# The first fold level of GpSimd in four instructions of 512 columns in place of one of 2048, in a recommendation tower

## The chip, the cores and the metric

The kernel runs on one core of a Trainium2 chip. Its time is the device time of one execution in microseconds (us); for a kernel it is the median of its runs. Five engines work side by side and meet at semaphores: TensorE (PE, with its weight loads PEld), VectorE (DVE), ScalarE (ACT), GpSimd (POOL) and SyncE (SP), which here only issues DMAs.

## The reference

For each of 1024 samples 32 rows of 32 numbers are looked up in 32 tables. Two layers of a compressed interaction network follow, then three dense layers. Cut to what matters:

```python
e = jnp.stack([tbl_0[ids[:, 0]], ..., tbl_31[ids[:, 31]]], axis=1)      # 1024 x 32 fields x 32
# twice: outer product over the fields, then a filter, then relu
z = jnp.einsum('bhd,bmd->bhmd', x0, prev).reshape(b, h * m, d)
cur = jax.nn.relu(jnp.einsum('bpd,pn->bnd', z, W[0]))                    # 128 maps
# W is 1024 x 128 in the first layer and 4096 x 128 in the second
z = jnp.sum(jnp.concatenate(outs, axis=1), axis=-1)                      # 256 numbers a sample
h = jnp.concatenate([z, dense_ctx], axis=1)
h = jnp.maximum(h @ W_top1 + b_top1, 0.0)
h = jnp.maximum(h @ W_top2 + b_top2, 0.0)
y = h @ W_top3
```

All is float32.

## The kernel before

A **batch tile** is 128 samples; there are eight. A **group** (G, 64 of them, eight per batch tile) is one batch tile with four of the 32 positions d, so 512 columns (sample, position). Groups are worked one after the other, and each engine runs its own list of instructions for a group, in the order in which the code writes them.

**First layer.** SyncE spreads the 32 fields of a group over partitions through memory (`repeated`, `pairs`), VectorE multiplies them in two instructions, of 3 x 512 and 2 x 512 columns (`make_pairs`, L479), and TensorE contracts the five blocks into `maps_sum` (`contract`, L587). ScalarE and VectorE split the result into a high and a low part (L395, L483), and VectorE adds it to a running sum (L492). This is done one group ahead, in between the steps of the second layer: the pairs after steps 0 and 1, the contraction's blocks after steps 2, 3, 4, 4 and 5.

**Second layer.** A group has eight steps (`STEPS`), and two **duos** of two positions each: steps 0 to 3 are duo 0, steps 4 to 7 duo 1. In a step TensorE makes four banks of 512 columns, each of three matmuls (`fill`, L610 to L612): two for ScalarE, two for VectorE. ScalarE scales its two banks by the fields, eight instructions of 128 columns, and writes them side by side into `scaled[:, duo]` (L413). VectorE multiplies its two banks by the fields and adds them into the first 128 columns of the same buffer, eight instructions in a chain (L530). After four steps `scaled[:, duo]` holds 2 x 2048 columns that have to be added up to 2 x 128.

**The fold.** That sum is GpSimd's (`fold_duo`, L301). It waits for ScalarE's and VectorE's last write to the duo, and halves the columns in three levels in place (L311: from 2 x 2048 to 2 x 1024, 2 x 512 and 2 x 256), then writes the last sum of 2 x 128 to `total` (L317). Each level waits for the one before at the semaphore `folded`. Two engines wait for `folded`: ScalarE before it writes into a duo's buffer again, in the next group (L403), and VectorE before it adds `total` to a running sum (`pool_total`, L500, after step 4 of the next group). The buffer is double, one per duo, so a duo's fold has the time of the other duo's four steps.

**The gathers.** GpSimd also issues the gathers of the next batch tile's rows (L297, one per field). `batch_tile` puts them behind the folds: of the 16 folds of a batch tile, the first eight are followed by 2, 3, 3, 3, 2, 3, 3, 3 gathers, the next three by none, and the last five by 2 each. The last batch tile has no gathers, and the one before it only the first 22.

The page of the profile names TensorE's operands by their tensors: `inner` are the banks of the second layer, `filter_full` in VectorE's rows is `pooled1_wide`, the running sum of L500, which shares its memory with a filter.

## Time and profile before

| | |
|---|---|
| median of 3 runs | 1886.84 us (1886.75 to 1888.93) |
| profiled execution | 1888.55 us, of which span 1886.5 us |
| granted TensorE clock, share of full speed | 0.998 |
| TensorE busy | 1779.4 us, 94% |
| VectorE busy | 1709.2 us, 91% |
| GpSimd busy | 1567.6 us, 83% |
| ScalarE busy | 1211.7 us, 64% |
| GpSimd: first three fold levels (L311) | 384 instructions, 1222.1 us |
| VectorE: pairs (L479) | 131 instructions, 322.8 us |
| VectorE: pool_total (L500) | 64 instructions, 214.6 us |
| GpSimd: gathers (L297, `gathered`) | 224 instructions, 214.2 us |

Busy is the time in which an engine had an instruction in work, waits inside an instruction included. The span runs from the first instruction to the last; the execution's own time has 2.05 us around it. The chain of waits is the list of what ended last, followed back from the end; an engine with a high share of busy time that is not in this chain costs nothing.

### The profile page before, as it was taken

What the parts mean: (1) busy time and instruction counts of PE and PEld (TensorE: products, weight loads), DVE (VectorE), ACT (ScalarE), POOL (GpSimd) and SP (SyncE); (2) the same over time, 40 slices, a digit from 0 to 9 for tenths busy, and PEclk for the clock granted to TensorE, in tenths of its full rate; (3) what the DMA queues carried; (4) which work ended last, traced back from release to release, by engine and by line L of the source; (5) the groups of instructions that cost most, each with busy time, mean ns of one, the idle gap of its engine ahead of it and who ended that gap; (6) DMA issues with size and microseconds to landing.
All of it is one profiled execution on the core that took longest, in us unless ns stands there. A gap on an engine that the chain in (4) does not pass through costs nothing.

```text
span 1886.5 us, 33784 instructions
## 1 busy us (share of the span) xinstructions
PE 1779.4 (94%) x6952; PEld 1292.0 (68%) x6952; DVE 1709.2 (91%) x4440; ACT 1211.7 (64%) x4368; POOL 1567.6 (83%) x782
## 2 busy tenths in 40 slices
PE   0699999999999999999999999999999999999998
PEld 0377677777776777767777777777777677777763
DVE  3399999999999999999999999999999999999992
ACT  1266676666666667666766666666676667667761
POOL 7299888997998989998889979899899987777771
PEclk9999999999999999999999999999999999999999
DMA  3212212213221211222121122113112221111100
GB/s 93 79 58 67 63 51 64 64 47 67 66 56 49 75 52 50 64 64 57 56 67 57 48 72 61 52 55 76 54 51 64 64 57 56 64 53 49 58 1 0
DMA packets 107088, 108.51 MB, mean 58 GB/s; under 512 B 40745, under 2 KB 62761, under 8 KB 107066
## 3 DMA queue, kind: packets, MB, share of 16 engines
q1 hardware_dynamic: 98873, 104.07, 17.6%
q0 software_dynamic: 8192, 4.21, 2.5%
q8 instruction: 6, 0.10, 0.0%
q14 instruction: 17, 0.13, 0.0%
HBM read 96.18 MB, written 8.39 MB: 55 GB/s over the span
## 4 chain that ended last, share of the span: by engine, by line
PE 72%; DVE 9%; POOL 9%; issue 5%; ACT 3%; DMA 2%; SPq 1%; DVEq 0%; POOLq 0%; ACTq 0%
PE inner L612 19%; PE inner L610 19%; PE inner L611 19%; PE maps_sum L587 13%; DVE pairs L479 6%; POOL scaled L311 5%; ACT scaled L413 3%; DVE scaled L530 3%; PE inner L669 2%; POOL embedded L297 2%; POOL gathered L297 1%; DMA pairs<-wrapped_fields 1%; DMA wrapped_fields<-early_t 1%; POOL total L317 0%; DMA embedded<-gathered 0%
## 5 line engine op out<-in xcount | busy, mean ns | idle before, releaser
L413 ACT ACTIVATE scaled<-inner,fields 128x128 f32<-128x128 f32 x4096 | 1115.0, 383 | 517.5 <-PE inner L612 504.3
L311 POOL TENSOR_TENSOR scaled<-scaled 128x2048 f32<-128x2048 f32 (+2 forms) x384 | 1222.1, 3183 | 200.2 <-DVE scaled L530 154.9
L530 DVE SCALAR_TENSOR_TENSOR scaled<-inner,fields,scaled 128x128 f32<-128x128 f32 x4096 | 1102.2, 339 | 83.2 <-ACT scaled L413 71.3
L610 PE MATMUL inner<-filter_high,maps_low 128*128 128x512 f32 x2048 | 916.0, 447 | 5.8 <-DVE scaled L530 4.1
L612 PE MATMUL inner<-filter_high,maps_high 128*128 128x512 f32 x2048 | 808.6, 395 | 0.0
L611 PE MATMUL inner<-filter_low,maps_high 128*128 128x512 f32 x2048 | 808.0, 395 | 0.0
L610 PEld LDWEIGHTS inner<-filter_high,maps_low 128*128 128x128 f32 x2048 | 384.8, 188 | 154.8 <-issue 33.0
L611 PEld LDWEIGHTS inner<-filter_low,maps_high 128*128 128x128 f32 x2048 | 385.1, 188 | 138.8 <-issue 60.1
L612 PEld LDWEIGHTS inner<-filter_high,maps_high 128*128 128x128 f32 x2048 | 384.2, 188 | 93.3
L587 PE MATMUL maps_sum<-pairs,filter_sum 128*128 128x512 f32 x640 | 327.5, 610 | 43.7 <-DVE pairs L479 43.7
L479 DVE TENSOR_TENSOR pairs<-pairs,repeated 128x1024 f32<-128x1024 f32 (+2 forms) x131 | 322.8, 2465 | 46.4 <-DMA pairs<-wrapped_fields 46.4
L297 POOL DMA_INDIRECT gathered<-in_tbl,ids_now x224 | 214.2, 956 | 58.9 <-issue 44.0
L500 DVE SCALAR_TENSOR_TENSOR filter_full<-total,filter_full 128x512 f32 (+1 forms) x64 | 214.6, 3353 | 2.9 <-POOL total L317 2.9
L587 PEld LDWEIGHTS maps_sum<-pairs,filter_sum 128*128 128x128 f32 x640 | 116.3, 190 | 121.9 <-DVE pairs L479 60.8
L317 POOL TENSOR_TENSOR total<-scaled 128x256 f32<-128x256 f32 x128 | 94.5, 738 | 10.0
L395 ACT ACTIVATE maps_high<-maps_sum 128x512 fp32r<-128x512 f32 x64 | 38.4, 600 | 70.8 <-PE maps_sum L587 70.8
L577 PE MATMUL turned<-identity,early 128*128 128x128 f32 x64 | 17.7, 276 | 50.5 <-ACT early L382 50.5
L483 DVE SCALAR_TENSOR_TENSOR maps_low<-maps_sum,maps_high 128x512 fp32r<-128x512 f32 x64 | 43.2, 675 | 3.9 <-ACT maps_high L395 3.9
L577 PEld LDWEIGHTS turned<-identity,early 128*128 128x128 f32 x64 | 9.0, 140 | 53.5 <-issue 49.9
L382 ACT ACTIVATE early<-embedded 128x128 f32 (+1 forms) x64 | 22.8, 356 | 35.3 <-DMA embedded<-in_tbl,ids_now 35.3
L492 DVE SCALAR_TENSOR_TENSOR pooled_wide<-maps_sum,pooled_wide 128x512 f32 (+1 forms) x64 | 43.4, 678 | 0.0
L297 POOL DMA_INDIRECT embedded<-in_tbl,ids_now x32 | 34.7, 1086 | 9.7 <-issue 9.4
(39 smaller groups left out, 166.6 us busy)
## 6 DMA issues: line engine op xcount, KB each, us to landing
pairs<-wrapped_fields SPq DMA_DIRECT2D x256, 256.0 KB
repeated<-wrapped_fields SPq DMA_DIRECT2D x64, 256.0 KB
wrapped_fields<-early_t SPq DMA_DIRECT2D x128, 64.0 KB, 1.6
pairs<-wrapped_fields SPq DMA_DIRECT2D x64, 64.0 KB, 11.9
gathered<-in_tbl,ids_now POOLq DMA_INDIRECT x224, 3.7
embedded<-gathered SPq DMA_DIRECT2D x7, 512.0 KB, 7.2
embedded<-in_tbl,ids_now POOLq DMA_INDIRECT x32, 2.5
top<-in_W_top SPq DMA_DIRECT2D x2, 256.0 KB, 3.1
```

The costliest lines, as they stand in the source:

```text
L297: pool.indirect_dma_start(landing[:, f, 0:WIDTH], None, tables[f][:, :], bass.IndirectOffsetOnAxis(ap=ids_now[:, f:f + 1], axis=0)).then_i ...
L311: nc.gpsimd.tensor_tensor(tiles[:, :, 0:width], tiles[:, :, 0:width], tiles[:, :, width:2 * width], ALU.add).then_inc(folded, 1)
L317: nc.gpsimd.tensor_tensor(here, tiles[:, :, 0:MAPS], tiles[:, :, MAPS:2 * MAPS], ALU.add).then_inc(folded, 1)
L413: last = nc.scalar.activation(scaled[:, duo, a, at:at + MAPS], s_banks[a][:, c * MAPS:(c + 1) * MAPS], ACT.Copy, scale=fields[:, par, j, i ...
L479: nc.vector.tensor_tensor(blocks, blocks, again, ALU.mult).then_inc(pairs_ready, 1)
L492: nc.vector.scalar_tensor_tensor(out=acc, in0=maps_sum[:, :], scalar=0.0, in1=acc, op0=ALU.max, op1=ALU.add).then_inc(pooled0_added, 1)
L500: nc.vector.scalar_tensor_tensor(out=acc, in0=total[:, par, :], scalar=0.0, in1=acc, op0=ALU.max, op1=ALU.add).then_inc(pooled1_added, 1)
L530: nc.vector.scalar_tensor_tensor(out=acc, in0=v_banks[step % 2 * 2 + a][:, c * MAPS:(c + 1) * MAPS], scalar=fields[:, par, duo * 2 + a, h: ...
L587: nc.tensor.matmul(maps_sum[:, :], filter0_sum[:, t, :], pairs[:, par, t, :], start=(t == 0), stop=(t == FULL)).then_inc(block_contracted, 1)
L610: nc.tensor.matmul(y[:, :], low, filter1_high[:, cols], start=True, stop=False)
L611: nc.tensor.matmul(y[:, :], high, filter1_low[:, cols], start=False, stop=False)
L612: nc.tensor.matmul(y[:, :], high, filter1_high[:, cols], start=False, stop=True).then_inc(inner_ready, 1)
```

## The change

The first level of the fold, one addition of 2 x 1024 columns, is written as four additions of 512 columns: the low half of both positions, then the high half. They touch different columns, and nothing is waited for between them; the second level waits for all four. The other levels, their waits and sizes stay. `FOLDS`, the number of increments of `folded` per fold, goes from 4 to 7, and with it what ScalarE and VectorE wait for.

```diff
-FOLDS = 4
+FOLDS = 7
...
-                for n, width in enumerate((1024, 512, 256)):
-                    if n:
-                        pool.wait_ge(folded, before + n)
+                for half in range(2):
+                    for a in range(2):
+                        low = slice(half * 512, (half + 1) * 512)
+                        high = slice(1024 + half * 512, 1024 + (half + 1) * 512)
+                        nc.gpsimd.tensor_tensor(tiles[:, a, low], tiles[:, a, low], tiles[:, a, high],
+                                                ALU.add).then_inc(folded, 1)
+                for n, width in enumerate((512, 256)):
+                    pool.wait_ge(folded, before + 4 + n)
                     nc.gpsimd.tensor_tensor(tiles[:, :, 0:width], tiles[:, :, 0:width], tiles[:, :, width:2 * width],
                                             ALU.add).then_inc(folded, 1)
-                pool.wait_ge(folded, before + 3)
+                pool.wait_ge(folded, before + 6)
```

GpSimd's list of instructions, at the first fold of the program, before:

```order
15 L311 TENSOR_TENSOR scaled<-scaled 128x2x1024 [waits chain_added,fill_scaled]
16 L311 TENSOR_TENSOR scaled<-scaled 128x2x512 [waits folded]
17 L311 TENSOR_TENSOR scaled<-scaled 128x2x256 [waits folded]
18 L317 TENSOR_TENSOR total<-scaled 128x256 [waits folded]
19 L297 DMA gathered<-in_tbl,ids_now 128x32 x2
```

The same place in the changed kernel:

```order
15 L312 TENSOR_TENSOR scaled<-scaled 128x512 [waits chain_added,fill_scaled]
16 L312 TENSOR_TENSOR scaled<-scaled 128x512 x3
17 L316 TENSOR_TENSOR scaled<-scaled 128x2x512 [waits folded]
18 L316 TENSOR_TENSOR scaled<-scaled 128x2x256 [waits folded]
19 L322 TENSOR_TENSOR total<-scaled 128x256 [waits folded]
20 L297 DMA gathered<-in_tbl,ids_now 128x32 x2
```

One row with waits has become one with waits and three without any; what stands before and behind it is the same, and so on all other engines.

## Rows read from the trace of the kernel before

**Rows 1.** The chain of waits in order of time, whole span: start us, us, what.

```profile
93.79 1.72 PE maps_sum L587 x4
...
1800.59 1.72 PE maps_sum L587 x4
```

**Rows 2.** The chain of waits, 896 to 1010 us.

```profile
923.52 1.72 PE maps_sum L587 x4
...
950.45 1.72 PE maps_sum L587 x4
```

**Rows 3.** The chain of waits, 340 to 460 us.

```profile
341.19 1.72 PE maps_sum L587 x4
...
357.30 4.68 DVE pairs L479
...
369.61 1.72 PE maps_sum L587 x4
...
453.56 1.72 PE maps_sum L587 x4
```

**Rows 4.** Timeline of GpSimd, 340 to 400: start, us, engine, line, operation.

```profile
366.52 0.74 POOL L317 TENSOR_TENSOR total<-scaled 128x256 f32<-128x256 f32 x1
...
370.87 8.81 POOL L311 TENSOR_TENSOR scaled<-scaled 128x2048 f32<-128x2048 f32 x3
```

**Rows 5.** Timeline of GpSimd, one fold of duo 1.

```profile
936.59 4.62 POOL L311 TENSOR_TENSOR scaled<-scaled 128x2048 f32<-128x2048 f32 x1 [1.00 <-DVE scaled L530]
...
941.28 3.79 POOL L311 TENSOR_TENSOR scaled<-scaled 128x1024 f32<-128x1024 f32 x1
...
945.15 2.15 POOL L311 TENSOR_TENSOR scaled<-scaled 128x512 f32<-128x512 f32 x1
947.38 0.74 POOL L317 TENSOR_TENSOR total<-scaled 128x256 f32<-128x256 f32 x1
```

**Rows 6.** Timeline of VectorE and TensorE beside that fold; L500's group by shape.

```profile
939.60 3.22 DVE L479 TENSOR_TENSOR pairs<-pairs,repeated 128x1536 f32<-128x1536 f32 x1
...
942.88 1.13 PE L587 MATMUL maps_sum<-pairs,filter_sum 128*128 128x512 f32 x2
...
L500 DVE SCALAR_TENSOR_TENSOR filter_full<-total,filter_full 128x512 f32 x60 | 205.6, 3427 | 0.0
```

**Rows 7.** Timeline of GpSimd, levels with no VectorE instruction of two SBUF inputs beside.

```profile
98.40 2.39 POOL L311 TENSOR_TENSOR scaled<-scaled 128x1024 f32<-128x1024 f32 x1
...
588.00 1.29 POOL L311 TENSOR_TENSOR scaled<-scaled 128x512 f32<-128x512 f32 x1
```

**Rows 8.** Timeline of GpSimd, neighbours without a wait between them.

```profile
0.32 0.10 POOL L692 MEMSET const-float32-0.0<- 128x1 f32 x1 [0.32 <-issue]
0.35 0.10 POOL L692 MEMSET const-float32-1.0<- 128x1 f32 x1
...
905.36 0.73 POOL L317 TENSOR_TENSOR total<-scaled 128x256 f32<-128x256 f32 x1
906.03 0.20 POOL L292 COPY ids_now<-ids_all 128x32 int32 x1
```

**Rows 9.** Timeline where a fold ends and ScalarE and TensorE reach its buffer.

```profile
948.39 2.17 ACT L413 ACTIVATE scaled<-inner,fields 128x128 f32<-128x128 f32 x8 [1.16 <-PE inner L612]
...
950.48 4.58 POOL L311 TENSOR_TENSOR scaled<-scaled 128x2048 f32<-128x2048 f32 x1
...
952.70 0.40 PE L610 MATMUL inner<-filter_high,maps_low 128*128 128x512 f32 x1
...
932.49 0.74 POOL L317 TENSOR_TENSOR total<-scaled 128x256 f32<-128x256 f32 x1
...
935.22 2.18 ACT L413 ACTIVATE scaled<-inner,fields 128x128 f32<-128x128 f32 x8 [0.62 <-PE inner L612]
...
937.82 0.40 PE L610 MATMUL inner<-filter_high,maps_low 128*128 128x512 f32 x1
...
590.21 4.12 ACT L413 ACTIVATE scaled<-inner,fields 128x128 f32<-128x128 f32 x15 [5.39 <-POOL total L317]
```

## Prediction

> **What bounds the kernel now.** I read the page's busy shares first, then the chain of waits in order of time, then the timeline of GpSimd, VectorE and TensorE around one group, because the shares decide nothing here: TensorE is busy 94%, VectorE 91%, GpSimd 83%.
>
> The chain in order of time gives the length of a group, since it shows the two middle blocks of the contraction (maps_sum, L587 x4) once per group. From 93.79 to 1800.59 there are 62 groups [rows 1], 27.53 us each. Where nothing else is in the chain a group takes 26.93 us [rows 2], and its rows are TensorE alone. So the floor is 26.93 us a group, and 62 x (27.53 - 26.93) = 37 us of the span is excess over it. That is all that this change could give back; start and tail it doesn't touch.
>
> The excess lies in particular groups. In one batch tile the first of four such groups takes 28.42 us (341.19 to 369.61) and the four together 112.37 (to 453.56) [rows 3], 4.65 over four floors. In each of them the chain leaves TensorE for VectorE's pairs multiplication (L479) and comes back when it ends. These are the groups in which GpSimd has two or three gathers behind every fold: its total (L317) ends at 367.26, three gathers follow, and the next fold starts at 370.87, 3.61 us later without a pause, so a gather costs 1.20 us [rows 4]. The fold of duo 1 takes 11.53 us in all (936.59 to 948.12) [rows 5], that of duo 0 8.81 + 0.08 + 0.74 = 9.63 [rows 4]. With six gathers that is 9.63 + 11.53 + 7.22 = 28.4, the period of these groups: GpSimd is full, it falls behind, and drags TensorE with it.
>
> How it drags is in the lengths. The pairs multiplication starts at 939.60 and ends at 942.82, 1.61 us after GpSimd's first level (936.59 + 4.62 = 941.21); pool_total (L500) takes 3.43 us on average for 512 columns [rows 5, 6]. The other way round the second level of the fold takes 3.79 us where it takes 2.39 alone, the third 2.15 against a clean 1.29 [rows 5, 7]. So a VectorE instruction with two SBUF inputs and a GpSimd addition exclude each other, instruction by instruction. In the group at the floor TensorE's contraction starts at 942.88, 0.06 after the pairs; when GpSimd's fold starts later, the pairs end later (4.68 us long at 357.30) and TensorE stands [rows 3, 6]. The Trainium skill, page "SBUF — State Buffer", section "Who interferes with whom", says the same: a VectorE instruction with two SBUF inputs and a GpSimd one that reads SBUF take turns, each for a whole instruction.
>
> **The change, part by part.** Per fold (128 folds) one addition of 2048 columns goes and four of 512 come. They need nothing of each other, so nothing stands between them but the queue. Levels two and three, total and gathers stay, with their waits. Three costs or gains:
>
> 1. Fixed cost of the three more instructions. A 512-column addition alone takes 1.29 us, and the 2048 one 4.62 or 4.58: four alone make 5.16. Between instructions that wait for each other the gap is 0.08 (947.38 against 945.15 + 2.15) [rows 5, 7, 9]. Without a wait there is one neighbour in the trace: total ends at 906.09 and the copy of ids starts at 906.03, 0.06 before [rows 8]. I take that: 4 x 1.29 - 3 x 0.06 = 4.98, which is 0.38 more than 4.60. Upper bound: the gap of waiting instructions, 5.16 + 0.24 = 5.40, +0.80. Lower bound: the four one-column fills at the start begin 0.03 apart while each takes 0.10 [rows 8]; then 3 x (1.29 - 0.07) + 1.29 = 4.95, hardly less; but if also the start of a piece hides under the piece before, only the columns count and the cost is 0. I take the copy's row, because it follows an addition.
>
> 2. VectorE waits for one piece of 1.29 us at most in place of the rest of 4.6. Its pairs request comes at 939.60, 3.01 after the fold's start, so it enters behind the third piece, at about 936.59 + 3 x 1.23 = 940.3, and ends near 941.9, 0.9 earlier than now. In a group with late gathers it ends by 939.60 + 1.2 + 1.6 = 942.4 after the same clock, before the contraction's 942.88 however late GpSimd is. The tie that makes the present excess is cut. At the floor itself it gives TensorE next to nothing, since the chain there is TensorE alone; the 0.06 above, on the 36 groups outside the full ones, bounds it at 2 us, and I take 2.
>
> 3. GpSimd's own stall stays. VectorE's three two-input instructions per group still fall into folds. One that enters between two pieces costs the overlap of 0.06 and the gap of 0.08 too, some 0.14 more than now, once in each fold.
>
> Together a fold takes 0.52 us more: 10.15 and 12.05. GpSimd's work is then the bound by another way: ScalarE may not refill a duo's buffer until it is folded (L403). Room for that: the fold of duo 1 ends at 948.12, ScalarE begins at 948.39 with TensorE's result (not the fold) as releaser, and ends its second bank at 950.56; TensorE wants that bank at 952.70 [rows 5, 9]. That leaves 2.14 us and a part of the 0.27, about 2.0 to 2.3. For duo 0: fold end 933.23, ScalarE 935.22 to 937.40, TensorE at 937.82: 1.87 + 0.42 = 2.3 [rows 9].
>
> The sum over one batch tile. From the fold of its first duo to that of the ninth there are 5 folds of duo 0, 4 of duo 1 and 22 gathers: 5 x 10.15 + 4 x 12.05 + 22 x 1.20 = 125.4. TensorE gives four groups, 107.7, plus from the first start (about 15.8 after ScalarE's group start, as the fold at 950.48 stands 15.26 after 935.22 [rows 9], plus some lag from the two-gather groups ahead, which need 22.2 + 4.8 = 27.0, just the floor) to the ninth fold's last allowed end, 0.3 after the next group's start (933.23 stands 1.99 before 935.22, and the room is 2.3): 107.7 + 27.2 - 15.8 = 119.1. TensorE must stand for 125.4 - 119.1 = 6.3 in place of 4.65: +1.65. The three duos without gathers then let GpSimd catch up. Seven of the eight batch tiles have gathers: five like this one, +8; the first and the third have other losses already (in the third ScalarE waits once, for 5.39 us, for a late fold [rows 9]), +2 together. Less the 2 of part 2: +8 us.
>
> The profiled execution took 1888.55 us, 2.05 outside the span of 1886.5; with +8 it would be 1896.6. The median shown is 1886.84, 1.7 below that execution, so the forecast as a median is 1886.84 + 8 = 1895 us. Its own range, with the fixed cost between 0.2 and 0.6 a fold: nine folds per tile and seven tiles, 63 x 0.2 = 12.6 either way, 1882 to 1908.
>
> **The rivals.** *The pieces are nearly free.* If the start of each hides (cost 0 to 0.2 a fold), the tile needs 9 x 0.3 = 2.7 us less than above, TensorE stands 3.6 instead of 4.65: 7 x -1.05 - 2 = -9 us, 1878; with cost 0 and no extra at a VectorE entry, 9 x 0.52 less, 1.6 a tile: -23, 1864. For it: the fills at 0.03 spacing, and the whole lag that is now passed on at once gets 2 us of room. Against it: the copy's row, and each doubling of columns costs 1.10 (1.29 to 2.39), so 0.19 us of 1.29 is fixed.
>
> *The lock isn't handed over between pieces.* Nothing separates them, so the next piece may already stand in line when VectorE asks, and VectorE waits for all four, 4.98 in place of 4.60. Then pairs end 0.38 later at the floor (36 groups, 0.38 each, since the contraction starts the moment they end) and GpSimd's full groups keep their tie at two longer folds (28 groups, 0.76): 14 + 21 = +35, 1922. Every handover in this trace was at an instruction that waited for its predecessor, so no row excludes this. The Trainium skill, page "GPSIMD Engine Reference", section "Instruction dispatch", speaks for it: a GpSimd core begins the next instruction as soon as its own share of the last is done, with no barrier between. No run here shows what VectorE gets in such a seam.
>
> *Costs and room cancel.* With +0.35 a fold the tile stands 125.4 - 9 x 0.17 - 119.1 = 4.8, as now: 1886.
>
> **How the numbers follow.** A measurement of this kernel can tell about 0.2%, 3.8 us, from no change. Forecast (pieces cost, lock handed over): 0.40, slower. Lock not handed over: 0.18, slower. Cancel: 0.18, same. Pieces nearly free: 0.24, faster. So slower 0.58, same 0.18, faster 0.24. The range takes the forecast's own, most of the faster case and the other slower one up to its value: 1874 to 1920.
>
> **What would show it.** Right if: four rows of about 1.29 us start some 1.23 apart; the first level spans 4.9 to 5.1 us where no VectorE instruction enters; pairs of 1536 columns take under 2.9 us everywhere; L500 falls from 3.43 to under 2; ScalarE's waits on the fold (L317) grow from one to several per batch tile, and the chain of waits goes through GpSimd in the gathering groups with pairs gone from it. Wrong if the pieces start under 1.15 us apart (then faster), or if pairs and L500 are as long as now (the lock stays), or if the full groups are slower with no ScalarE wait on the fold.

## The result and the profile after

The changed kernel takes 1922.24 us, the median of four runs (1920.40 to 1922.98); the kernel before, timed beside it, 1887.17 (1886.75 to 1888.93). The ratio is 1.0183, with a 95% interval of 1.0165 to 1.02. It is 35 us slower. The forecast was 1895, in a range from 1874 to 1920: the sign came out as forecast, the size is over four times as large and the time lies outside the range.

The page of the changed kernel (line engine op out<-in xcount | busy us, mean ns of one | idle time just before them, what ended most of it). By the inserted lines L311 has become L312 for the pieces and L316 for the other two levels, and every later line is 5 higher (L413 is L418, L479 is L484, L500 is L505, L530 is L535, L587 is L592):

```profile
span 1918.3 us, 34168 instructions
...
PE 1791.3 (93%) x6952; PEld 1299.4 (68%) x6952; DVE 1677.8 (87%) x4440; ACT 1208.3 (63%) x4368; POOL 1628.4 (85%) x1166
...
L312 POOL TENSOR_TENSOR scaled<-scaled 128x512 f32<-128x512 f32 x512 | 721.6, 1444 | 151.4 <-DVE scaled L535 128.0
```

ScalarE is busy as before, TensorE 12 us more, VectorE even 31 us less (1677.8 in place of 1709.2), and GpSimd has 61 us more. Nothing in these totals is 35 us of lost time; it has to be looked for in the periods, as ahead of the prediction. Three groups by shape, pool_total and the two pairs multiplications (L505 and L484 after; below them the pairs before, L479; pool_total before is in [rows 6]):

```profile
L505 DVE SCALAR_TENSOR_TENSOR filter_full<-total,filter_full 128x512 f32 x60 | 189.4, 3156 | 0.0
L484 DVE TENSOR_TENSOR pairs<-pairs,repeated 128x1536 f32<-128x1536 f32 x63 | 181.0, 2873 | 1.3 <-DMA pairs<-wrapped_fields 1.3
L484 DVE TENSOR_TENSOR pairs<-pairs,repeated 128x1024 f32<-128x1024 f32 x63 | 124.0, 1968 | 0.0
...
L479 DVE TENSOR_TENSOR pairs<-pairs,repeated 128x1536 f32<-128x1536 f32 x63 | 232.5, 3691 | 2.3 <-DMA pairs<-wrapped_fields 2.3
...
L479 DVE TENSOR_TENSOR pairs<-pairs,repeated 128x1024 f32<-128x1024 f32 x63 | 86.9, 1380 | 0.0
```

The multiplication of 1536 columns fell from 3.69 us on average to 2.87, pool_total only from 3.43 to 3.16, and the change had been expected to take it under 2. The second multiplication, of 1024 columns, even rose from 1.38 to 1.97, so a part of VectorE's wait only moved there. And the waits between engines (engine line <- waited for: us in total, times, longest us):

```profile
ACT scaled L418 <- POOL total L322: 93.2, 40, 6.5
...
PE maps_sum L592 <- DVE pairs L484: 46.3, 18, 11.0
PEld inner L615 <- DVE scaled L535: 41.2, 47, 2.7
```

ScalarE now waits 40 times for a fold to end, where before it waited once [rows 9]. TensorE still waits for the pairs, and new are its waits for VectorE's chain (41.2 us in the weight loads, 6.2 before).

The chain of waits gives the groups' lengths (start us, us, what; the first and the last row answer to [rows 1], the stretch between to [rows 3]):

```profile
93.84 1.72 PE maps_sum L592 x4
...
343.22 1.72 PE maps_sum L592 x4
...
362.05 5.03 DVE pairs L484
374.71 1.72 PE maps_sum L592 x4
401.45 1.72 PE maps_sum L592 x4
419.94 5.02 DVE pairs L484
434.01 1.72 PE maps_sum L592 x4
...
460.98 1.72 PE maps_sum L592 x4
...
1832.93 1.72 PE maps_sum L592 x4
```

From 93.84 to 1832.93 are 62 groups, 28.05 us each in place of 27.53: the excess over the floor of 26.93 has grown from 37 to 69 us, and these 32 us are the whole change of the span. (From here on "excess" is this: the 62 groups' time less 62 x 26.93.) The batch tile that took 112.37 us for four groups [rows 3] shows another pattern: 31.49, 26.74 and 32.56 us. One group of two runs at the floor, and the other pays for both, with a pairs multiplication of 5.0 us in the chain. By the prediction such a length was to be gone everywhere. Counted over all batch tiles, 30 of the 32 us lie in such groups, those with two or three gathers behind each fold; the others are about as long as before.

How it comes about is in the timelines around that 5.02 (start us, us, engine, line, operation; rows that belong together are merged by the view, x4 is four instructions). GpSimd, then VectorE:

```profile
417.35 0.94 POOL L297 DMA_INDIRECT gathered<-in_tbl,ids_now  x1 [0.30 <-issue]
418.30 5.02 POOL L312 TENSOR_TENSOR scaled<-scaled 128x512 f32<-128x512 f32 x4
423.40 6.00 POOL L316 TENSOR_TENSOR scaled<-scaled 128x1024 f32<-128x1024 f32 x2
...
419.93 5.02 DVE L484 TENSOR_TENSOR pairs<-pairs,repeated 128x1536 f32<-128x1536 f32 x1
```

VectorE asks for the lock that it shares with GpSimd at 419.93, in the second piece. The four pieces end at 423.32 and none of them is stretched; the multiplication ends at 424.95, 1.63 us later, which is its own length. It has waited for all four pieces: VectorE got in at none of the three seams. The next fold but one, in the same kernel:

```profile
447.07 1.30 POOL L312 TENSOR_TENSOR scaled<-scaled 128x512 f32<-128x512 f32 x1 [3.21 <-DVE scaled L535]
448.32 1.30 POOL L312 TENSOR_TENSOR scaled<-scaled 128x512 f32<-128x512 f32 x1
...
450.83 2.81 POOL L312 TENSOR_TENSOR scaled<-scaled 128x512 f32<-128x512 f32 x1
...
450.08 2.42 DVE L484 TENSOR_TENSOR pairs<-pairs,repeated 128x1536 f32<-128x1536 f32 x1
```

Here it asks in the third piece (the second ends at 449.62), takes 2.42 us, and the fourth piece takes 2.81 in place of 1.29: VectorE got in at the next seam, as the prediction had it. What differs is what stands ahead of the fold: a gather that ends 0.01 us before, or an idle 3.21 us. I sorted all requests of the pairs and of pool_total that fall into a first level by that. In folds that start 0.01 or 0.02 us behind a gather, 60 of 61 waited for all four pieces; in folds that start after a gap of 0.10 us or more, all 60 got in at the next seam.

One thing more comes behind this 5.02: TensorE's clock falls. TensorE in stretches (us, busy us and matmuls, granted clock as a share, DMA share, GB/s) and its first matmuls after the stall:

```profile
422.50:425.00 2.50, 0.05 (x1) 0.92 0.19 52
425.00:426.00 1.00, 1.00 (x1) 0.50 0.00 0
...
427.00:428.00 1.00, 1.00 (x4) 0.50 0.25 98
428.00:430.00 2.00, 2.00 (x10) 1.00 0.27 95
...
425.00 2.07 PE L592 MATMUL maps_sum<-pairs,filter_sum 128*128 128x512 f32 x2 [2.46 <-DVE pairs L484]
...
367.13 1.13 PE L592 MATMUL maps_sum<-pairs,filter_sum 128*128 128x512 f32 x2 [2.41 <-DVE pairs L484]
```

The last row is the same place two groups earlier. The kernel before, at the pairs multiplication of 4.68 us [rows 3]:

```profile
362.00:364.00 2.00, 1.97 (x7) 1.00 0.14 38
...
362.03 1.13 PE L587 MATMUL maps_sum<-pairs,filter_sum 128*128 128x512 f32 x2 [1.40 <-DVE pairs L479]
```

There, after 1.40 us of standing, the clock stays at 1.00, and the two matmuls take 1.13 us. At 425.00, after 2.46 us, it is at 0.50, the level of 1.2 GHz, until about 428.1, and they take 2.07. TensorE then works 3.1 us at half speed and loses 1.5. But at 367.13, after 2.41 us, they take 1.13 as before. Within its 62 groups the changed kernel stands 14 times for about 2.3 to 2.5 us; the clock falls at seven of these places, for 3.4 us each, and what separates the seven from the others no run here shows. The kernel before has no such drop between its groups. Seven times 1.5, some 10 us, is what TensorE lost by it; how much of that reached the kernel's time is taken up behind the experiments.

### The profile page after: what moved, and what is told of

The parts are those of the page before. It is cut to its first block, busy times and chain, and to the rows that moved or that the text cites. A ratio compares the mean times of both kernels' runs of the same rounds, so it can differ in the third digit from the quotient of the medians.

```text
span 1918.3 us, 34168 instructions
## 1 busy us (share of the span) xinstructions
PE 1791.3 (93%) x6952; PEld 1299.4 (68%) x6952; DVE 1677.8 (87%) x4440; ACT 1208.3 (63%) x4368; POOL 1628.4 (85%) x1166
## 4 chain that ended last, share of the span: by engine, by line
PE 74%; DVE 9%; POOL 8%; issue 6%; DMA 1%; ACT 1%; DVEq 0%; SPq 0%; POOLq 0%; ACTq 0%
PE inner L615 20%; PE inner L617 20%; PE inner L616 20%; PE maps_sum L592 13%; DVE scaled L535 5%; DVE pairs L484 4%; POOL scaled L312 3%; POOL scaled L316 2%; PE inner L674 2%; POOL embedded L297 2%; POOL gathered L297 1%; DMA pairs<-wrapped_fields 1%; ACT scaled L418 1%; PE turned L582 0%; POOL total L322 0%
## 5 line engine op out<-in xcount | busy, mean ns | idle before, releaser
L418 ACT ACTIVATE scaled<-inner,fields 128x128 f32<-128x128 f32 x4096 | 1111.9, 382 | 551.8 <-PE inner L617 452.4
L535 DVE SCALAR_TENSOR_TENSOR scaled<-inner,fields,scaled 128x128 f32<-128x128 f32 x4096 | 1101.6, 340 | 146.8 <-ACT scaled L418 117.0
L615 PE MATMUL inner<-filter_high,maps_low 128*128 128x512 f32 x2048 | 925.8, 452 | 23.1 <-DVE scaled L535 21.2
L312 POOL TENSOR_TENSOR scaled<-scaled 128x512 f32<-128x512 f32 x512 | 721.6, 1444 | 151.4 <-DVE scaled L535 128.0
L316 POOL TENSOR_TENSOR scaled<-scaled 128x1024 f32<-128x1024 f32 (+1 forms) x256 | 561.2, 2192 | 20.1
L592 PE MATMUL maps_sum<-pairs,filter_sum 128*128 128x512 f32 x640 | 327.7, 611 | 46.3 <-DVE pairs L484 46.3
L484 DVE TENSOR_TENSOR pairs<-pairs,repeated 128x1024 f32<-128x1024 f32 (+2 forms) x131 | 308.3, 2354 | 45.5 <-DMA pairs<-wrapped_fields 45.5
L505 DVE SCALAR_TENSOR_TENSOR filter_full<-total,filter_full 128x512 f32 (+1 forms) x64 | 196.7, 3074 | 3.4 <-POOL total L322 3.4
L592 PEld LDWEIGHTS maps_sum<-pairs,filter_sum 128*128 128x128 f32 x640 | 121.3, 192 | 110.3 <-DVE pairs L484 46.6
```

The lines of the kernel that those rows point to most:

```text
L312: nc.gpsimd.tensor_tensor(tiles[:, a, low], tiles[:, a, low], tiles[:, a, high], ALU.add).then_inc(folded, 1)
L316: nc.gpsimd.tensor_tensor(tiles[:, :, 0:width], tiles[:, :, 0:width], tiles[:, :, width:2 * width], ALU.add).then_inc(folded, 1)
L418: last = nc.scalar.activation(scaled[:, duo, a, at:at + MAPS], s_banks[a][:, c * MAPS:(c + 1) * MAPS], ACT.Copy, scale=fields[:, par, j, i ...
L484: nc.vector.tensor_tensor(blocks, blocks, again, ALU.mult).then_inc(pairs_ready, 1)
L505: nc.vector.scalar_tensor_tensor(out=acc, in0=total[:, par, :], scalar=0.0, in1=acc, op0=ALU.max, op1=ALU.add).then_inc(pooled1_added, 1)
L535: nc.vector.scalar_tensor_tensor(out=acc, in0=v_banks[step % 2 * 2 + a][:, c * MAPS:(c + 1) * MAPS], scalar=fields[:, par, duo * 2 + a, h: ...
```

## The experiments

The theory with which I went on, theory A in the expectations: *the missing handover.* The pieces cost what was forecast, and the loss beyond it comes from the seams behind gathers, where VectorE now waits for all four. The rival, theory B: *the load.* GpSimd is simply full, each added us of fold costs several us of time, and what VectorE waits for matters little.

**A wait before each piece.** Each of the four pieces waits for the one before, as the levels of the kernel before do, so that the lock can be passed on at each.

```diff
                         low = slice(half * 512, (half + 1) * 512)
                         high = slice(1024 + half * 512, 1024 + (half + 1) * 512)
+                        if half or a:
+                            pool.wait_ge(folded, before + half * 2 + a)
```

> The changed kernel, but each of the four pieces waits for the one before it. Theory A (seams): behind a gather the lock does not pass to VectorE between pieces that wait for nothing, and that is most of the 35 us lost; a wait at each seam brings the handover back in every fold. Then no pairs instruction of 1536 columns takes over 3.0 us (in the changed kernel about 15 take 5.0), L500 stays under 2.2 us, and although each fold is 0.4 us longer than in the changed kernel the time does not grow by the 26 us that this costs: 1910 to 1930. Theory B (load): the fixed cost of the pieces on a full GpSimd is the whole loss, 0.4 us a fold made +35; then another 0.4 a fold gives about 1950 whatever VectorE's waits are.

Measured: 1930.17 us (1928.75 to 1931.93), ratio 1.0227 (1.021 to 1.0245). The timeline of GpSimd for the pieces of one fold, the groups by shape and the waits of this kernel (L314 are its pieces, L486 the pairs, L507 pool_total, L420 ScalarE's step):

```profile
363.26 7.70 POOL L314 TENSOR_TENSOR scaled<-scaled 128x512 f32<-128x512 f32 x4
...
L486 DVE TENSOR_TENSOR pairs<-pairs,repeated 128x1536 f32<-128x1536 f32 x63 | 134.2, 2130 | 3.0 <-DMA pairs<-wrapped_fields 3.0
...
L507 DVE SCALAR_TENSOR_TENSOR filter_full<-total,filter_full 128x512 f32 x60 | 66.7, 1112 | 0.0
...
ACT scaled L420 <- POOL total L324: 222.3, 82, 6.4
PEld inner L617 <- ACT scaled L420: 147.4, 295, 3.5
```

With a wait at every seam VectorE gets in everywhere, behind gathers too: pool_total takes 1.11 us on average, a third of before, and the longest pairs multiplication 2.74. The seams are 0.08 us wide, and the folds take 10.43 and 12.32 us. And the kernel is the slowest so far. What had been VectorE's waits has become ScalarE's: 222 us of waiting for folds, passed on to TensorE. TensorE's clock falls only twice between the groups, for 3.4 us. The time is at the upper end of what theory A had said, and 20 us under the 1950 of theory B. So the number does not speak against the handover: two folds are 0.65 us longer than in the change, the next run prices that at some 17 us, and the kernel lost 8 against the change. What it does show is that handing the lock over everywhere does not make up for the longer folds.

**The load alone.** The kernel before, whole first level, with one extra addition of 96 columns (on a scratch tile) in each fold, which the total waits for: GpSimd gets the length of the change and none of its seams.

```diff
...
+                nc.gpsimd.tensor_tensor(idle[:, 0:96], idle[:, 0:96], idle[:, 96:192], ALU.add).then_inc(folded, 1)
+                pool.wait_ge(folded, before + 4)
```

> The kernel before, first level whole, with one more small addition of 96 columns on spare memory in every fold (about 0.40 us and a wait of 0.08, 0.48 a fold). It prices GpSimd's load alone, with VectorE's waits left as they were. Theory A: the 28 full groups are tied to GpSimd's pace, 2 x 0.48 each: +27, 1914, and pairs stay at 3.2 to 4.7 us. Theory B: load is the whole loss, 0.48 against the changed kernel's 0.40 to 0.5: 1922 to 1930. Only if load hardly matters would it stay under 1900.

Measured: 1913.15 us (1912.49 to 1913.58), ratio 1.0135 (1.0118 to 1.0152). The addition, one group by shape, and ScalarE's waits for a fold:

```profile
L316 POOL TENSOR_TENSOR idle<-idle 128x96 f32<-128x96 f32 x128 | 49.9, 390 | 10.0
...
L483 DVE TENSOR_TENSOR pairs<-pairs,repeated 128x1536 f32<-128x1536 f32 x63 | 238.3, 3782 | 0.8 <-DMA pairs<-wrapped_fields 0.8
...
ACT scaled L417 <- POOL total L321: 109.0, 77, 6.1
```

The folds take 10.09 and 12.00 us here, 22.09 for both; the change has 10.03 + 12.07 = 22.10, the kernel before 21.15. So 0.94 us more per two folds costs 25 us, about 27 us of time for each us. This is the time that theory A had given (1914), and under theory B's 1922 to 1930. The excess grows from 37 to 61 us, 24 of the change's 32. The clock falls five times between the groups. The change has the same length and loses 9 us more, although its pairs multiplications are 0.9 us shorter on average than here: length alone explains most of the loss, and not all.

**A waited instruction between gather and pieces.** An addition of one column ahead of each fold, and the first piece waits for it. No fold then starts right behind a gather, and the seams themselves stay without waits.

```diff
+                nc.gpsimd.tensor_tensor(mark[:, 0:1], mark[:, 0:1], mark[:, 1:2], ALU.add).then_inc(aligned, 1)
+                pool.wait_ge(aligned, G * DUOS + duo + 1)
...
                 for half in range(2):
```

> The changed kernel, and ahead of each fold, behind the gathers, one addition of a single column whose end the fold waits for, so that all of GpSimd is idle when the first piece starts. Cost about 0.3 us a fold. Theory A in its narrow form (what spoils the seams is that the fold starts right behind a gather, on cores that are not in step): the third or second piece is the long one in every fold, no pairs instruction of 1536 columns over 2.9 us, L500 under 2.1 us, time 1900 to 1920. If only the missing wait at the seams matters and not the gather, pairs stay at 5.0 us in a dozen groups and the time is 1935 or more. Theory B: 0.3 a fold more: 1940 or more.

Measured: 1941.14 us (1940.16 to 1942.57), ratio 1.0284 (1.0267 to 1.0301): 21 us above theory A's 1900 to 1920, and within theory B's 1940 or more. GpSimd and VectorE at the place that answers to the 5.02 above:

```profile
421.59 0.21 POOL L309 TENSOR_TENSOR mark<-mark 128x1 f32<-128x1 f32 x1
422.04 7.55 POOL L317 TENSOR_TENSOR scaled<-scaled 128x512 f32<-128x512 f32 x4 [0.24 <-DVE scaled L540]
...
422.68 2.26 DVE L489 TENSOR_TENSOR pairs<-pairs,repeated 128x1536 f32<-128x1536 f32 x1
```

The mechanism is as supposed: all 129 requests that fall into a first level get in at the next seam, behind gathers too. What decides is thus what stands directly ahead of the row of pieces, not the seam. But the mark and its gap cost 0.45 us a fold, and that outweighs it. Two kernels that hand the lock over everywhere are slower than the change, both with longer folds, and a kernel with the change's length and none of its seams has most of its loss: the length is the main cause, and the missing handover is not.

**Two pieces instead of four.** The first level in two additions of 1024 columns, no waits between.

```diff
...
+                for a in range(2):
+                    nc.gpsimd.tensor_tensor(tiles[:, a, 0:1024], tiles[:, a, 0:1024], tiles[:, a, 1024:2048],
+                                            ALU.add).then_inc(folded, 1)
...
```

> The first level in two instructions of 1024 columns (one per position), nothing waited for between them: one seam in place of three, 2 x 2.39 - 0.05 = 4.73 against 4.60. Theory A (seams spoilt behind gathers, plus load): the fold pair grows by about 0.5 us with the stall at the seam; load at the 25 us per us of fold pair that the run with a small extra addition gave makes +8 to +13, and pairs behind a gather still take 4.7 to 5 us: 1895 to 1905. Theory B (only the number of instructions counts): a third of the changed kernel's loss, 1899. If two pieces are as slow as four (1915 or more), the seams and not the instructions cost the time.

Measured: 1898.80 us (1898.17 to 1902.09), ratio 1.0061 (1.0045 to 1.0078), which both theories had allowed, so it does not decide between them. Folds of 9.76 and 11.67 us: 0.28 more for both than before, for 11 us.

**Pieces in some folds only.** The two halves of the change apart: four pieces only in the 41 folds that have no gather ahead, and, in the second kernel, only in the 87 others. The choice is made when the program is built (`whole` says which folds keep the one addition; the second kernel negates it).

```diff
...
+                if whole(bt, g * DUOS + duo):
+                    nc.gpsimd.tensor_tensor(tiles[:, :, 0:1024], tiles[:, :, 0:1024], tiles[:, :, 1024:2048],
+                                            ALU.add).then_inc(folded, 4)
+                for half in range(0 if whole(bt, g * DUOS + duo) else 2):
-                for half in range(2):
```

> Only the 41 folds that have no gather ahead of them (three of each batch tile with gathers, the last tile and the end of the one before) are done in four pieces, the other 87 in one instruction. Both theories: no loss, since these folds have room and hand the lock over: 1882 to 1889, L500 near 1 us in the last tile. Over 1895 would say that something else in the four pieces costs time.

Measured: 1882.69 us (1881.11 to 1884.59, ten runs), ratio 0.9974 (0.9965 to 0.9984), as expected.

> The other part of the change: four pieces only in the 87 folds with gathers ahead of them, the 41 others whole. The 41 alone gained 5.5 us. If the two parts add up, this is 35 + 5 us above the kernel before: 1924 to 1930. If instead the short waits in the free folds only make up for lag that the other 87 cause, or the 41 cannot gain beside them, it is 1915 to 1924.

Measured: 1921.20 us (1921.07 to 1921.57), ratio 1.0176 (1.0159 to 1.0193). This is in the second of the two ranges that the expectation had. The whole loss is in the folds that have gathers ahead; 61 of these 87 start without a pause, which is where GpSimd has no time to spare and where VectorE doesn't get in. Both conditions lie in the same folds, so this pair does not part them. In the others the change gains: the excess falls from 37 to 33 us, and the kernel is faster by 5 us, just above what can be told. The two don't add up to the change (33 - 5 is 28, not 35). The halves meet in the same batch tile; how the 7 us arise was not looked into.

**Gathers spread over ten folds.** If GpSimd's being full is the cause, then taking away the fullness should show it. `REST_DUOS` says over how many folds of a batch tile its 22 gathers are laid; 8 made it two or three behind each. The first of two kernels is the one before, the second the changed one.

```diff
-REST_DUOS, FIRST_EARLY = 8, 11
+REST_DUOS, FIRST_EARLY = 10, 11
```

> The kernel before (first level whole), with the first 22 gathers of a batch tile behind its first ten folds (2, 2, 2, 2, 3, 2, 2, 2, 2, 3) in place of its first eight (2, 3, 3, 3, 2, 3, 3, 3). What both theories say of the kernel before is that its 37 us over the floor come from GpSimd being full in the three-gather groups. With 4 or 5 gathers a group GpSimd needs 26.0 to 27.2 us against the floor of 26.93: most of the 37 us should go: 1850 to 1862. If it stays above 1875, the pairs' wait for GpSimd's first level costs TensorE time for another reason than GpSimd's load.

Measured: 1912.64 us (1911.23 to 1916.06), ratio 1.0136 (1.0119 to 1.0153), a clear miss.

> The changed kernel with the same spread gathers. Its fold pair takes 22.1 us, with 4 gathers 26.9, with 5 28.1: just full. If the loss of the change is load in the full groups (fixed cost of the pieces, 18 us of the 32) and VectorE's 5 us waits there (14 us), the change should now cost far less than 35 us: 5 to 15 us over the run with spread gathers and a whole first level, 1858 to 1875. If the four pieces cost time in every group, the distance stays at 30 us or more.

Measured: 1944.68 us (1944.11 to 1945.61), ratio 1.0301 (1.0284 to 1.0318), a miss too. Why shows in the chain of the first kernel, and in the waits for the pairs' transfer:

```profile
463.13 12.38 DMA pairs<-wrapped_fields
...
DVE pairs L479 <- DMA pairs<-wrapped_fields: 91.0, 12, 37.7
```

All groups run at the floor (26.9 to 27.2 us), the full ones too, except one in each of the seven batch tiles, which takes 33 to 36, and one of 32.7 in the third, which is long in the kernel before too. In the seven VectorE waits for a transfer (12 such waits, seven more than without the change of this number). The gathers now end one fold before the next batch tile's rows are needed, and SyncE's copy of 512 KB to `embedded` follows them; that this copy delays the pairs' transfer is how I read it, not tested by itself. The spreading worked, and hit something else. The distance between the two kernels is 32 us, which the expectation had put down to pieces that cost time in every group. The groups' lengths say otherwise: most run at 26.7 to 27.4 us in the second kernel too. In five batch tiles one group takes 31.6 to 31.9 us where the first kernel has 27.2, and the group that waits for the transfer is up to 2 us longer in most.

**Gathers over nine folds.** One fold more of distance for that copy.

```diff
-REST_DUOS, FIRST_EARLY = 8, 11
+REST_DUOS, FIRST_EARLY = 9, 11
```

> The kernel before with the first 22 gathers of a batch tile behind its first nine folds (2, 2, 3, 2, 3, 2, 3, 2, 3), no group with six. Behind ten folds every group but one per batch tile ran at the floor of 26.93 us, and that one stood 6 to 9 us because the copy of the gathered rows came too late; one fold earlier is 13 us of room. Load reading: GpSimd needs 9.63 + 11.53 + 5 x 1.20 = 27.2 us in a group with five gathers, so each of four groups loses 0.2 to 0.3 in place of 4.7 per batch tile, and no stall for the copy: 1887.5 - 7 x 3.6 = 1862, 1856 to 1868. If the copy still comes too late, 1885 or more, with one period over 30 us per batch tile.

Measured: 1858.77 us (1857.76 to 1859.64), ratio 0.9846 (0.9829 to 0.9862), as expected (1856 to 1868) and the fastest of all kernels here, 28 us ahead of the kernel before. Its chain in the batch tile of [rows 3], and GpSimd there:

```profile
336.96 1.72 PE maps_sum L587 x4
353.06 3.43 DVE pairs L479
364.11 1.72 PE maps_sum L587 x4
...
391.23 1.72 PE maps_sum L587 x4
...
363.18 0.94 POOL L297 DMA_INDIRECT gathered<-in_tbl,ids_now  x1 [0.30 <-issue]
364.14 8.78 POOL L311 TENSOR_TENSOR scaled<-scaled 128x2048 f32<-128x2048 f32 x3
```

The groups take 27.15 us in place of 28.42. With five gathers per group GpSimd needs 9.63 + 11.53 + 5 x 1.20 = 27.2 us, so the period is still GpSimd's, and of the 37 us excess 8 are left.

> The changed kernel with the same nine. Fold pair 22.1 us, with five gathers 28.1: GpSimd is over full by 1.2 us a group, less the room of about 2 us once. Load reading: 3 to 5 us a batch tile, plus some of VectorE's long waits behind gathers: 20 to 35 us above the whole level with nine, 1882 to 1897, since what the change costs is its load wherever GpSimd is full. If the three-gather groups alone made the loss, it is within 10 us of the other.

The changed kernel with the same spread: 1898.39 us (1895.46 to 1900.24), ratio 1.005 (1.0033 to 1.0067), 1 us above what was expected. The four pieces cost 40 us on this base, where load was expected to make it 20 to 35: five gathers and 22.10 us of folds are 28.1 us, and groups that had all but fitted no longer do. The 28 full groups at 28.1 in place of 27.15 us are some 27 of the 40; the first of them in a batch tile takes 30.3 us in most, and why was not looked into. VectorE waits for all four pieces in 62 of 71 requests behind gathers.

> Nine as above, and four pieces only in the folds without gathers ahead (two of each batch tile, the last tile and the end of the one before). With the old gathers the pieces in the free folds gained 5 us, because the pairs beside them ended sooner while GpSimd was late. With GpSimd no longer late there is little to gain: 0 to 3 us below the whole level with nine. If it is slower than that one, the pieces cost even in a fold with room.

Four pieces in the folds without gathers ahead, with the same spread: 1860.89 us (1860.12 to 1862.27), ratio 0.9855 (0.9839 to 0.9872). That is 2 us above the whole first level with nine, too little to tell, where 0 to 3 below was expected. The 5 us that this gave on the old base are not to be had here. The whole first level with nine folds of gathers stays the best.

## Why the prediction was right and wrong

**Cost of the pieces: right.** The seam has -0.04 to -0.06 us (forecast -0.06), the first level 5.02 where nothing enters it (4.98), the folds 10.03 and 12.07 us (10.15 and 12.05). The copy's row [rows 8] was the right neighbour to take.

**VectorE waits for one piece at most: wrong.** This was step 2, and it was put as true of every place. It holds for the 60 requests in folds that had a gap ahead of them and for one of 61 in folds right behind a gather, and those are the ones in the full groups. It was right that the lock can be handed over at a seam without a wait, and wrong that it always is. Two of the signs that the prediction had named failed by it: in 14 of 63 groups the pairs take 4.0 us or more (up to 5.33) where under 2.9 was forecast for all, and pool_total takes 3.16 where under 2 was forecast. The prediction said that the tie which makes the excess is cut. It was cut and tied again at four pieces, 0.4 us longer than before.

The rows on which this turned were there: GpSimd's first level stands 0.02 behind a gather in the full groups, and 3.61 us of gathers without a pause were in [rows 4]. But nothing before showed what a seam without a wait does, and this the prediction had said.

**The sum over a batch tile: its form was right, two of its terms were not.** The sum can be read off every trace: the distance from ScalarE's start of the tile's first group to the first fold, GpSimd's stretch from there to the end of the ninth fold, the distance from that end to ScalarE's next group start, less five floors, 134.65 us. In the changed kernel, for the batch tile used above (GpSimd's first and last row, ScalarE's two):

```profile
318.06 1.31 POOL L312 TENSOR_TENSOR scaled<-scaled 128x512 f32<-128x512 f32 x1
...
443.11 0.74 POOL L322 TENSOR_TENSOR total<-scaled 128x256 f32<-128x256 f32 x1
...
300.82 2.17 ACT L418 ACTIVATE scaled<-inner,fields 128x128 f32<-128x128 f32 x8 [0.67 <-PE inner L617]
...
445.70 2.17 ACT L418 ACTIVATE scaled<-inner,fields 128x128 f32<-128x128 f32 x8 [0.63 <-PE inner L617]
```

That is 318.06 - 300.82 = 17.24, 443.85 - 318.06 = 125.79, 445.70 - 443.85 = 1.85: 10.23 us of standing. The last column is the mean of the seven batch tiles with gathers:

| us | to the first fold | GpSimd, nine folds and 22 gathers | to ScalarE's next start | TensorE stands | mean of seven |
|---|---|---|---|---|---|
| forecast | 15.8 | 125.4 | -0.3 | 6.3 | |
| before | 15.34 | 122.40 | 0.81 | 3.90 | 4.42 |
| load alone | 15.86 | 125.55 | 1.49 | 8.25 | 7.83 |
| the change | 17.24 | 125.79 | 1.85 | 10.23 | 9.74 |
| a wait before each piece | 16.75 | 127.91 | 0.29 | 10.31 | 10.67 |
| the mark ahead | 17.27 | 129.36 | 0.29 | 12.27 | 12.22 |
| before, nine folds | 15.32 | 117.95 | 2.07 | 0.70 | 0.89 |

The middle term, GpSimd's work, was forecast within 0.4 us. The mis-sized ones are the two at the ends, 1.4 and 2.2 us, which the prediction had as one, the 119.1 us that TensorE allows. *The start:* the groups with two gathers a fold ahead of the full ones need 22.10 + 4.8 = 26.9 us, which the prediction called "just the floor" with "some lag". The lag isn't small, 1.9 us more than in the kernel before (17.24 against 15.34), and nothing works it off before the full ones begin. *The end:* the room of 2.0 to 2.3 us was counted as if TensorE could let ScalarE start after it. Where GpSimd sets everything (the two kernels with 0.29) ScalarE starts 0.29 after the fold, never before it. In the change it is 1.85, and there it goes with the clock: in the three batch tiles without a drop the distance is 0.4 and TensorE stands 7.1 to 8.8 us, in the four with one or two it is 1.85 to 2.03 and 10.2 to 13.1 us. That the one makes the other is not shown; with the load alone a batch tile with a drop has 0.29.

**The gain from the cut tie: not there.** By the prediction's own rows the same sum for the kernel before gives 5 x 9.63 + 4 x 11.53 + 22 x 1.20 = 120.7, less 119.1, so 1.6 us of standing, where the trace showed 4.65 (3.90 by the table's distances). The forecast set its 6.3 against these 4.65. So it priced the longer folds at 9 x 0.52 = 4.7 us a batch tile and took some 3 off again, 21 us over seven tiles, for the tie that would be cut. This is most of why a load of 33 us came out as 8. No run shows any of that gain. In the kernel with a wait before each piece the lock is handed over everywhere; GpSimd's stretch is 5.5 us longer there than in the kernel before (127.91 against 122.40), and TensorE stands 6.4 us more. So what the kernel before stood came from GpSimd's load, and the pairs in its chain were where that came out: nine folds of gathers, which leave the lock as it was, took 29 of the 37 us of excess away.

**The clock: not in the prediction at all.** Its sum took a us of standing as a us of time. What were two stalls (groups of 28.42 and 27.77 us) has become one (26.74 and 32.56; with the load alone 26.94 and 30.96), and at about half of the long ones the clock falls. The 10 us that TensorE loses by it in the change are the most that the clock can have cost. How much did reach the time is open, and the executions of a single kernel say that it can be next to nothing. The kernel with pieces only behind gathers took 1921.07 to 1921.57 us in four executions, at granted clocks of 0.996, 0.996, 0.990 and 0.988; between the ends of that row lie, as an estimate from 3.4 us at half speed each, nine drops. With the load alone it was 1912.49 us at 0.995 and 1913.05 to 1913.58 at 0.991 and 0.992. The change itself took 1920.40 us at 0.992 and 1922.98 at 0.989.

**Where the 35 us went.** Of the span's 32 us 24 are the load: an experiment of its own, with the length of the change's folds and whole first levels, made the excess grow by that much. There remain 8, for the handover that fails behind gathers and for two more drops of the clock, and no run parts these two. The table gives the handover from another side. The load alone lengthened GpSimd's stretch in its batch tile by 3.15 us, for the 24. At that price the change's 3.39 are 26 of its 32 us, and 6 are left. The wait before each piece adds 2.12 us to the stretch, 16 us by the same price, and the excess grew by 9 (to 78): 7 came back. The mark adds 3.57, 27 us, and it grew by 23 (to 92): 4 came back. So the missing handover has some 4 to 7 us of the 32. These shares are estimates; each way to repair the handover lengthened the folds, so none shows its share alone. What the experiments do show is that repairing it in those ways doesn't pay.

With the lock handed over everywhere GpSimd goes from fold to gather to fold without a pause, 10.43 + 12.32 + 6 x 1.20 = 29.95 us for a full group with six gathers, as its groups of 30.0 us show, ScalarE waits for it, and TensorE for ScalarE.

**The rivals.** "The lock isn't handed over between pieces", 1922 us, has the measured time, and is still only in part what happened. Its mechanism holds for the folds behind gathers and not for the others, where it had 14 us: the groups outside the full ones mostly run at 26.7 to 27.3 us and have not become longer by 0.38. Of the span's 32 us 30 are in the full groups, for which it had 21. It met the number by luck, as one term too many and one too small cancelled. The rule that it stood on, the Trainium skill's page "GPSIMD Engine Reference", section "Instruction dispatch" (the cores take the next instruction with no barrier between), agrees with the pieces that start 0.04 to 0.06 us before the last one's end. It was given a chance of 0.18. "Nearly free" and "costs and room cancel" fell with the 25 us of the load alone.

**The direction was right**, and so was the mechanism of the loss by length (GpSimd as the bound, ScalarE's waits on the fold, from 1 to 40). The size was not: 8 us in all, where the load alone took 25, because step 2's gain was taken off.

## What to carry to other kernels

Where an engine has no pause in some stretch, a longer row of instructions on it costs about its length times the number of rows there, whatever waits it shortens elsewhere: first ask whether the engine that would be waited for less is the one that is full, and take load off that one (here one number, eight folds to nine, gave 28 us). A split that lets another engine in only pays where the first engine has time: here in 41 of 128 folds. When a gain is added up, put the same sum to the kernel before as well: here it gave 1.6 us of standing where the trace had 4.65, and the difference was taken for a gain. And before counting on a lock being passed on at a seam, look at what stands ahead of the row: here a seam with a wait always passed it on, and one without did not where the row stood right behind a gather.

## What the runs showed of the hardware

The shared access of GpSimd and VectorE was known as one that goes instruction by instruction: the Trainium skill, page "SBUF — State Buffer", section "SBUF: two separate sides", says that whoever starts first gets the shared pair for the whole instruction. The trace agrees where GpSimd's instructions wait for each other or where the row began after a pause (a multiplication of 1536 columns that asked there took 1.75 to 2.5 us), and differs for a row of four right behind a gather: there it was kept over up to four instructions, 5.02 us, in 60 of 61 cases of the changed kernel and 62 of 71 of the one with gathers over nine folds. With one waited addition of 0.2 us between gather and row it was passed on again in all 129 cases. Whether it is the gather that matters or only the missing pause is not parted: no row of pieces that began without a pause behind anything else was asked for the lock before its last piece.

Why is open. A possible reason is that a gather leaves GpSimd's cores out of step, so that one is always in the next piece while another still is in the last, and a wait brings them together. The only hint in the traces is that gathers start 1.25 us apart and show 0.94 to 0.96 of busy time, which would fit a gather that goes on behind its row on some core. No run looked at single cores.

A 512-column addition alone takes 1.29 us and one of 96 columns 0.39, one of a single column 0.20. Between 96 and 512 columns that is 2.2 ns a column, and the rest, some 0.18 us, each instruction pays.
